# A gate that starts with two units side by side, and a reordered attention prologue

### What does this kernel compute?

```python
x = x + L0(_gn(x), w_in, w_qk, w_out, rel_bias)     # attention, 8 heads of 64, T = 1024
x = x + L1(_gn(x), W, b, threshold)                 # gate

def L0(x, ...):
    xr = einsum('bcft,hc->bhft', x, w_in).reshape(B, h * f, T)
    qk = einsum('bct,dc->bdt', xr, w_qk)            # q and k of each head
    sim = (q @ k.T + bias[rel_bias]) * f ** -0.5
    out = softmax(sim) @ v
    return einsum('bhft,ch->bcft', out, w_out)

def L1(u, W, b, threshold):
    gated = u * sigmoid(einsum('bcnd,ed->bcne', u, W) + b)
    return where(abs(gated) < threshold, 0.0, gated)
```

### What was edited?

1. Way into the gate. Units 0 and 1 run side by side: for each row block k, TensorE takes the products of both as soon as the head of block k is there, and those with the rest one block later. `outproj` and `x1` of chunk 0 go two blocks ahead instead of all at once, in two PSUM banks; `outproj` of chunk 1 comes in unit 2 (four of them) and then one in each unit. Two of the four copies of the attention output out of PSUM (`own_head`) go behind the normalisation of chunk 0.
2. Prologue. The bias rows of heads 0 and 1 are made on POOL (before: head 0 on ACT, head 1 on DVE); the copies of q and k heads of head 1 into `QA` and `KA` are DMAs and no longer made by DVE; `qk_rests` of head 0 come behind the maxima; `qk_rests(1, 0)` before head 0 and `qk_rests(1, 1)` within it; ScalarE mixes the splits of the later weights between those of q and k; the stacked output weights `KN` are made in the first phase.
3. Products without use (`idle_products`, 384 columns of 32 bit, two matmuls in the trace for one): four before the barrier and three behind it, where there were six behind it; two more among the turns; one and four around the first `outproj`, one more before the moments and one in front of each half of the first scores.

```diff
@@ copies of the heads of q and k of head 1 (SyncE)
+            for half in range(2):
+                copy_heads(1, half)
@@ barrier (TensorE)
+            idle_products(bank(0), 4)
             end_phase(pe, 1)
-            idle_products(bank(0), 6)
+            idle_products(bank(0), 3)
@@ way into the gate (TensorE)
-            for k in range(TB):
-                outproj(0, k)
-
-            for n in range(PIECES):
+            idle_products(bank(1), 1)
+            outproj(0, 0)
+            outproj(0, 1)
+            idle_products(bank(1), 4)
+            def first_units(k, l, wp, gp):
+                for e in range(FIRST):
+                    mm = pe.matmul(bank(e), wp[:, k, e * P:(e + 1) * P], gp[0][:, k, :],
+                                   start=(k == 0 and l == 0), stop=(k == TB - 1 and l == 2))
+                    if k == TB - 1 and l == 2:
+                        mm.then_inc(mm_rdy, 1)
+
+            for k in range(TB + 1):
+                if k + 2 < TB:
+                    outproj(0, k + 2)
+                if k < TB:
+                    wait_u_head(pe, k)
+                    first_units(k, 0, WH, GH)
+                    first_units(k, 1, WL, GH)
+                if k:
+                    wait_u_rest(pe, 0, k - 1)
+                    first_units(k - 1, 2, WH, GL)
+
+            for n in range(FIRST, PIECES):
...
                 for k in range(TB):
-                    if k == TB // 2 and cc + 1 < NCH:
-                        outproj(cc + 1, e)
+                    if n == FIRST and k >= TB - 2 - FIRST:
+                        outproj(1, k - TB + 2 + FIRST)
+                    elif k == TB // 2 and FIRST < n < UNITS - TB - 1:
+                        outproj((n + 1) // TB + 1, (n + 1) % TB)
@@ ScalarE, prologue
             qk_heads(0, 0)
+            wqk_head(2)
             qk_heads(0, 1)
-            for h in range(2, NH):
-                wqk_head(h)
+            wqk_head(3)
+            wqk_head(4)
+            qk_heads(1, 0)
+            wqk_head(5)
+            wqk_head(6)
+            qk_heads(1, 1)
+            wqk_head(7)
             load_table(ACT.Exp)
@@ ScalarE, gate
             for k in range(TB):
                 normalise(0, k)
+            own_head(2)
+            own_head(3)
+            normalise(1, 0)
             for n in range(PIECES):
-                if cc + 1 < NCH:
-                    normalise(cc + 1, e)
+                if n + 1 < UNITS - TB:
+                    normalise((n + 1) // TB + 1, (n + 1) % TB)
@@ GpSimd, prologue
+            for h in range(2):
...
+                nc.gpsimd.tensor_scalar(QA[h][MROW:KROWS, :], basemask[MROW:KROWS, :], basea[MROW:KROWS, h:h + 1],
+                                        basec[MROW:KROWS, h:h + 1], ALU.mult, ALU.add).then_inc(base_rdy, 1)
@@ VectorE, prologue
-                if h == 1:
-                    nc.vector.tensor_copy(QA[s][0:64, cols], QB[s][0:64, cols])
-                    nc.vector.tensor_copy(KA[s][0:64, cols], KB[s][64:P, cols])
...
             for u in range(MUSES):
-                if u in (1, 4):
-                    qk_rests(0, u // 4)
+                if u == MUSES - 1:
+                    qk_rests(0, 0)
                 m_read(0, u)
+            qk_rests(0, 1)
             v_sums()
+            qk_rests(1, 0)
@@ VectorE, way into the gate
-            for k in range(1, 4):
-                x1(0, k)
-                if k == 2:
-                    own_rest(1)
+            x1(0, 1)
             for k in range(TB):
                 if k % 2 == 0:
                     head_part(0, k)
                     dve.wait_ge(gh_rdy, k // 2 + 1)
                     nc.vector.tensor_tensor(GL[0][:, k, :], U[0][:, k, :], GH[0][:, k, :], ALU.subtract).then_inc(gl_dve, 1)
-                if k + 4 < TB:
-                    x1(0, k + 4)
+                if k + 2 < TB:
+                    x1(0, k + 2)
+                if k == 4:
+                    own_rest(1)
             for cc in range(2, NCH):
                 own_rest(cc)
+            x1(1, 0)
+            head_part(1, 0)
             for n in range(PIECES):
-                if cc + 1 < NCH:
-                    x1(cc + 1, e)
-                    head_part(cc + 1, e)
+                if n + 1 < UNITS - TB:
+                    x1((n + 1) // TB + 1, (n + 1) % TB)
+                    head_part((n + 1) // TB + 1, (n + 1) % TB)
```

More of the change, by code:

```diff
@@ L57 @@
 YBUFS = 4
+FIRST = 2
 UNITS = NCH * TB
@@ L314, in build @@
             "o_weighted", "last_y_shared", "products_of_y", "products_of_y_summed", "early_moments_summed"))
+        kh_rdy = sem("output_weights_split")
         kn_rdy = sem("stacked_weights")
@@ L382, in wait_rest, with wait_u_head, out_bank @@
                 eng.wait_ge(lo_done, h * (TB - len(POOL_J)) + j + 1 - by_pool)
+        OWN_PAIR = (2, 6)
+        def wait_u_head(eng, k):
+            if k % 2 == 0:
+                eng.wait_ge(gh_rdy, k // 2 + 1)
+            else:
+                eng.wait_ge(gh_act, k // 2 + 1)
+        def out_bank(n):
+            return bank(4 + n % 2) if n < TB else bank(4 + n % 3)
         def wait_u_rest(eng, cc, k):
@@ L614, in _ @@
                             mm.then_inc(xt_bank, 1)
+                    if half == 0 and q < 2:
+                        idle_products(bank(CB), 1)
             def project(h, half, blocks=range(CB)):
@@ L649, in m_use @@
                             pe.wait_ge(qk_lo, h * 2 + half + 1)
-                        if h >= 2:
-                            pe.wait_ge(qk_cp[half], 32 * (h - 1))
+                        if h >= 1:
+                            pe.wait_ge(qk_cp[half], 32 * h)
                     if u == 0:
@@ L684, in scores @@
                     pe.wait_ge(d_ld[s], cur // 2 * 32 + 32)
-                    pe.wait_ge(qk_lo, cur * 2 + 2)
+                    if cur:
+                        pe.wait_ge(qk_lo, cur * 2 + 2)
                 for half in range(2):
+                    if j == 0 and not cur:
+                        idle_products(bank(2), 1)
                     if j == 0:
@@ L691, in scores @@
                             pe.wait_ge(row_rdy, half + 1)
+                            pe.wait_ge(qk_lo, half + 1)
                     wait_turn(pe, prev, cur, 2 * j + half)
@@ L790, in _ @@
                 for k in range(TB):
-                    mm = pe.transpose(bank(2 * b + k // 4)[:, (k % 4) * P:(k % 4 + 1) * P],
+                    mm = pe.transpose(bank(OWN_PAIR[b] + k // 4)[:, (k % 4) * P:(k % 4 + 1) * P],
                                       xrT[:, k, b * P:(b + 1) * P], ident)
@@ L801, in outproj @@
                     pe.wait_ge(on_ld[cc - 1], 6 * 16)
-                if n >= 3:
+                if n == TB:
+                    pe.wait_ge(os_lo, NCH)
+                if n >= TB:
                     pe.wait_ge(x1_done, n - 2)
+                elif n >= 2:
+                    pe.wait_ge(x1_done, n - 1)
                 if cc:
@@ L807, in outproj @@
                     for r in range(2):
-                        mm = pe.matmul(bank(4 + n % 3)[:, r * CH // 2:(r + 1) * CH // 2], oN[2 * (cc - 1) + r][:, k * P:(k + 1) * P],
+                        mm = pe.matmul(out_bank(n)[:, r * CH // 2:(r + 1) * CH // 2], oN[2 * (cc - 1) + r][:, k * P:(k + 1) * P],
                                        KN[:, :, :].rearrange("p f c -> p (f c)"), start=True, stop=True)
@@ L812, in outproj @@
                 for l, part in enumerate((KH, KL)):
-                    mm = pe.matmul(bank(4 + n % 3), oS[:, cc, k * P:(k + 1) * P], part[:, :, :].rearrange("p f c -> p (f c)"),
+                    mm = pe.matmul(out_bank(n), oS[:, cc, k * P:(k + 1) * P], part[:, :, :].rearrange("p f c -> p (f c)"),
                                    start=l == 0, stop=l == 1)
                 mm.then_inc(op_rdy, 1)
-            idle_products(bank(5), 1)
+            idle_products(bank(5), 2)
             pe.wait_ge(mom_rdy, 2)
-            pe.matmul(bank(7)[:, 0:2 * TB], gavg, mom[:, :, :].rearrange("p a k -> p (a k)"),
+            pe.matmul(bank(0)[:, 0:2 * TB], gavg, mom[:, :, :].rearrange("p a k -> p (a k)"),
                       start=True, stop=True).then_inc(gm_rdy, 1)
-            for k in range(TB):
-                outproj(0, k)
-            for n in range(PIECES):
+            idle_products(bank(1), 1)
[19 more added lines that the diff above has]
+            for n in range(FIRST, PIECES):
                 cc, e, a, z = piece(n)
@@ L830, in _ @@
                     pe.wait_ge(gate_rdy, n - 3)
-                elif n % 2 == 0:
-                    pe.wait_ge(os_lo, n + 2)
+                elif n == 2:
+                    pe.wait_ge(os_lo, 2)
                 for k in range(TB):
-                    if k == TB // 2 and cc + 1 < NCH:
-                        outproj(cc + 1, e)
+                    if n == FIRST and k >= TB - 2 - FIRST:
+                        outproj(1, k - TB + 2 + FIRST)
+                    elif k == TB // 2 and FIRST < n < UNITS - TB - 1:
```

(48 more changed lines are left out.)

### Where does the old version spend its time?

The page is one execution under the profiler, slowest core; times in us unless marked ns, Lnnn a source line. Parts: engine busy times, 40 slices in busy tenths (PEclk is TensorE's granted clock), DMA queues, the critical chain, the costliest instruction groups (busy, mean ns, idle before and its releaser), DMA issues.

```text
span 496.7 us, 9724 instructions; the slowest of 8 cores (490.8 to 496.7 us)
## 1 busy us (share of the span) xinstructions
PE 455.2 (92%) x3916; PEld 246.0 (50%) x3916; DVE 358.4 (72%) x543; ACT 313.7 (63%) x450; POOL 189.2 (38%) x143
## 2 busy tenths in 40 slices
PE   0789979879999999999999997799999999999995
PEld 0234346436565656565656565244444444444444
DVE  1397868998898989898989988976654444443234
ACT  2549856969798989888888876833434334332222
POOL 0000025525171818171817680324444434433222
PEclk9989989989999999999999999799999999999999
DMA  7999936000505141423020440131111111111111
GB/s 201 330 335 331 316 109 128 4 7 1 160 16 121 55 110 65 95 81 86 5 74 8 159 182 1 33 85 42 65 42 44 64 44 43 65 42 44 63 44 63
DMA packets 22844, 46.74 MB, mean 94 GB/s; under 512 B 8768, under 2 KB 11328, under 8 KB 21776
## 3 DMA queue, kind: packets, MB, share of 16 engines
q1 hardware_dynamic: 22800, 46.13, 30.4%
HBM read 34.93 MB, written 8.42 MB: 87 GB/s over the span
## 4 chain that ended last, share of the span: by engine, by line
PE 78%; DVE 15%; DMA 4%; issue 1%; ACT 1%; SPq 0%; DVEq 0%; ACTq 0%
PE ps L840 34%; PE ps L627 7%; DVE mxp L1259 5%; PE ps L656 4%; PE ps L696 4%; PE ps L697 4%; DVE area L1276 3%; PE ps L577 3%; PE ps L582 3%; PE ps L720 3%; PE ps L722 2%; DMA xT<-x 2%; PE ps L728 2%; PE ps L701 2%; DMA area<-area 2%; PE ps L545 2%
## 5 line engine op out<-in xcount | busy, mean ns | idle before, releaser
L840 PE MATMUL ps<-area,WH 128*128 128x512 f16 (+1 forms) x528 | 154.7, 376 | 0.0
L840 PE MATMUL ps<-area,WL 128*128 128x512 f16 (+1 forms) x264 | 99.2, 376 | 0.0
L1034 POOL TENSOR_TENSOR area<-area 128x1024 f16<-128x1024 f32 x25 | 54.3, 2173 | 87.4 <-ACT area L957 87.3
L1259 DVE TENSOR_REDUCE mxp<-ps 128x1 f32<-128x512 f32 x128 | 80.1, 679 | 3.3 <-PE ps L660 2.6
L840 PEld LDWEIGHTS ps<-area,WH 128*128 128x128 f16 x528 | 51.9, 98 | 55.5 <-issue 2.2
L957 ACT ACTIVATE area<-area 128x1024 f16<-128x1024 f32 x64 | 67.6, 1057 | 13.5 <-PE ps L728 12.2
L952 ACT ACTIVATE area<-ps 128x512 f32<-128x512 f32 x128 | 68.9, 588 | 8.7 <-PE ps L701 3.9
L1116 POOL TENSOR_TENSOR yT<-xrT,xT 128x512 f32<-128x512 f32 (+1 forms) x32 | 40.1, 1252 | 81.7 <-DVE xrT L1443 81.7
L1276 DVE TENSOR_TENSOR area<-area 128x1024 f16<-128x1024 f32 x39 | 60.1, 1542 | 8.9 <-ACT area L957 8.6
L1441 DVE TENSOR_TENSOR xrT<-area,yT 128x512 f32<-128x512 f32 (+1 forms) x33 | 30.7, 930 | 44.0 <-ACT yT L1008 43.3
L656 PE MATMUL ps<-area 112*128 112x512 f16 x128 | 47.2, 383 | 5.1 <-DVE area L1247 1.9
(11 more groups left out here) (175 smaller groups left out, 785.3 us busy)
## 6 DMA issues: line engine op xcount, KB each, us to landing
xT<-x SPq DMA_DIRECT2D x16, 1024.0 KB, 15.2
xT<-x_own SPq DMA_DIRECT2D x8, 1024.0 KB, 6.8
out<-yT SPq DMA_DIRECT2D x31, 256.0 KB, 2.5
xT<-W SPq DMA_DIRECT2D x8, 512.0 KB, 4.7
WL<-w_qk SPq DMA_DIRECT2D x1, 1792.0 KB, 22.2
area<-bias_vectors SPq DMA_DIRECT2D x16, 96.0 KB, 3.4
area<-area SPq DMA_DIRECT2D x24, 64.0 KB, 2.3
area<-bias_vectors SPq DMA_DIRECT2D x16, 48.0 KB, 6.0
```

The source lines that it names most:

```text
L840: mm = pe.matmul(bank(n % 4)[:, 0:z - a], wp[:, k, e * P:(e + 1) * P], gp[s][:, k, a:z], start=(k == 0 and l == 0), stop=(k == TB - 1 and ...
L1034: nc.gpsimd.tensor_tensor(Plo[j % 2], P32[j % 2], Phi[j % 2], ALU.subtract).then_inc(lo_pool, 1)
L1259: nc.vector.tensor_reduce(mxp[:, i, half:half + 1], MB, AX.X, ALU.max).then_inc(m_free, 1)
```

### How fast was the old version?

| | |
|---|---|
| measured, median of three | 497.72 us |
| the profiled execution | 498.6 us, span of its slowest core 496.7 us |
| PE, DVE, ACT, POOL busy | 92%, 72%, 63%, 38% of the span |
| L840, products of the gate | 792 matmuls of 128x512, 376 ns each as recorded |
| L1259, maxima of a row half (DVE) | 128, 679 ns each |
| L990, `normalise` (ACT) | 32, 812 ns each |
| L957, head of the exponentials (ACT) | 64, 1057 ns each |
| L1276, rest of them (DVE) | 39, 1542 ns each |
| L1034, the same on POOL | 25, 2173 ns each |

### What was predicted before the run?

TensorE was taken to bound the kernel from unit 0 of the gate to the end. 497.7 - 2.5 (gate) - 1.3 (prologue) = 493.9 us, put at 493.7 for earlier prologue turns, range 490.2 to 497.3.

### Did it help?

The edit saved 0.7% of the run time.

| | before | after |
|---|---|---|
| time, median | 497.80 us | 494.06 us |
| ratio to before | | 0.993 (95% interval 0.9916 to 0.9944) |
| slowest core of the profiled execution | 496.7 us | 492.8 us |
| median core of it | 492.5 us | 490.2 us |
| second moments to the end, median of cores | 185.25 us | 182.84 us |

The second moments are the statistics of the norm ahead of the gate, the sums those of the norm ahead of the attention. The two stretches are differences in the traces: from the first matmul of the first norm's statistics (L598, after L615) to the one on the second moments (L819, after L847), and from there to the end of the last VectorE instruction.

What follows compares the result with a forecast made beforehand.

Steps and rivals of the forecast that it cites:

- The pair of units gains 4.5 us: Way into the gate: units 0 and 1 side by side both end about 326 us, where unit 1 ended about 331.3.
- A new wait of 2 us at unit 8: Gate: last rest of chunk 1 comes about 365.4 us, where unit 8 asks for it about 363.3.
- The forecast of 2.5 us: Gate, net: 4.5 us gained by units 0 and 1 side by side, less 2 us of new wait at unit 8.
- If the clock is held by the added products: Way into the gate: condition for units 0 and 1 ending about 326 us; before, granted clock 0.52 from 318 to 323.
- The slow side that I named: Way into the gate: gaps between blocks halve TensorE's clock through both units, taking the 4.5 us; slower by over 0.5%: chance 0.09.
- My 499.5 us: Whole kernel's time if half clock takes the 4.5 us away while the wait at unit 8 and the barrier stay.
- the barrier of 0.4 us: Prologue: four idle products before the barrier delay it by about 0.4 us.
- The prologue gains 1.3 us: Prologue: VectorE loses bias rows (0.55 us) and four copies of 0.28 us, 1.7 us in all; barrier 0.4 us later.
- as TensorE is full behind it: Prologue: reason given for counting 1.3 us as gained, TensorE having no idle time behind the barrier.
- The sum, 493.7 us: Whole kernel: 493.9 us from gate and prologue, with earlier turns of the prologue perhaps adding a little.

### Why was the prediction right in its time, and where a term was wrong?

The main cause of the measured outcome, 494.06 us for 497.80 (ratio 0.993), is that TensorE does the products of unit 1 of the gate in the time in which the blocks of unit 0 arrive, at full clock. With the way into the gate alone changed the kernel took 493.70 us, ratio 0.992 (0.9887 to 0.9953), and the stretch from the second moments to the end was 182.84 us on its cores, as with the whole change, against 185.25 us before.

**The pair of units gains 4.5 us: right in kind, and in size only on the slowest core, 0.9 us too much on the median one.** Counted from the second moments, unit 0 alone ended after 16.6 us in the median core before and the pair ends after 17.9 us, so 24 more matmuls (5.2 us of TensorE's time) cost 1.3 us. Unit 1 had ended after 22.0 us: its output projection started at 19.18, and 0.22 us and half a unit of 2.59 us followed. The pair ends at 20.50 - 2.59 = 17.9 us on every core. That is 4.1 us, of which 0.44 us are two output projections still owed: 3.6 us, 0.9 less than my 4.5, which had those already taken off. The forecast was read from the slowest core, where the clock had cost 1.0 us more; there it comes to 4.6 us. The blocks are not what came sooner: the first was there 2.5 us earlier, but the last rest came after 17.3 us instead of 15.2.

**A new wait of 2 us at unit 8: right in kind, 0.8 us too long.** It is 1.2 us. VectorE's loop turns in 5.14 us as read. Counted from the second moments, unit 8 asks for the rest after 55.8 us (forecast 55.2) and goes on after 57.0 (forecast 57.3). The sum of the gate closes: 4.1 - 0.44 - 1.2 = 2.4 us in the median core, measured 185.25 - 182.84 = 2.4 us, and 3.4 us in the slowest. The forecast of 2.5 us meets the median by luck, as 0.9 us too much for the pair and 0.8 us too much for the wait cancel.

**"If the clock is held by the added products": it has to be, and they hold it.** With six of the seven calls of idle products around the second moments and the first output projections taken out, three cores kept a clock of 1.00 and a stretch of 182.8 us, and five fell to 0.50 and took 184.6 to 185.2 us. With them all eight cores stay at 1.00. The Trainium skill, "TensorE: Matmul & The Clock Gate", section "What's actually happening", says that the same kernel loses a different number of matmuls to the half clock from run to run, as the watch on activity runs free of the kernel. The trace agrees in that eight cores of one program split in two kinds, at 1.00 and 0.50; that the free-running watch is what split them it can't show. The slow side that I named, half clock through both units, so lay in wait on five cores of eight, at 1.8 to 2.4 us and not the whole gain. (My 499.5 us for it does not follow from its terms: the sum of 493.9 without the 4.5 us is 498.4, and the wait of 2.0 and the barrier of 0.4 us on 497.7 are 500.1.) The clock alone is no gain: in the old order one core, with the prologue alone changed, had a clock of 1.00 all through and still took 185.25 us, because unit 0 then waited 1.5 us for its blocks. Idle products in the gaps of the old order, which held the clock at 1.00 on seven cores from 8 us behind the moments on, made the stretch longer, 186.05 us, as the blocks came no sooner and unit 0 started 1.4 us later.

**The prologue gains 1.3 us: wrong, it gains nothing that shows.** The step that failed is that what VectorE saves arrives at the heads, "as TensorE is full behind it". The terms were there: the barrier comes 0.40 us later (3.21 us behind the sums, not 2.81), and the maxima of head 0 still end 1.35 us earlier. But the first split of exponentials starts 34.0 us behind the sums instead of 32.5, and the projections of head 2 after 52.6 instead of 52.9 us, so 0.3 us are left there and none at the second moments. With the prologue alone changed the mean span was 492.7 us for 492.6. I had counted VectorE's instructions and not followed the first scores. Their second half now waits for the rests of q and k (0.77 us behind the idle products) and starts 32.4 us behind the sums on one core, where it was 30.9. With those rests put back among the maxima the wait was gone, but two calls of idle products of about 0.65 us each stood ahead of the scores and the maxima ended later again, so the second half started after 32.3 us and the mean span stayed at 490.2 us. The half clock, which five cores have there, explains at most 0.7 us: the first split starts after 33.65 us on the three cores with the full clock and up to 34.35 us on the others, and cores with the full clock had it after 32.2 to 32.7 us before. What takes the last 0.3 us between head 2 and the second moments, and whether the prologue would gain without the idle products among the scores, wasn't tried and stays open.

**The sum, 493.7 us.** It holds within 0.4 us, with a wrong term in it and a gain on the slowest core that the terms don't hold; that the two about cancel is luck. The median core gained 2.3 us (492.5 to 490.2 in the profiled executions); with the gate alone changed the mean core gained 3.0 (492.6 to 489.6, same chip). The slowest core, which the time is taken from, gained more: 4.0 us in the mean with the gate alone changed, from 495.2 (seven executions) to 491.2 (three). Before, five cores took 185.2 us in the gate's stretch and three took 0.2 to 1.0 us more, where the clock was half from 8 to 12 us behind the moments; after, all are within 0.03 us. From the slowest profiled core to the slowest this stretch alone is 186.23 - 182.84 = 3.4 us shorter. That this is what brings 2.4 to the measured 3.7 us is argued from two traces; no run held it apart.

### What carries over to other kernels?

Where a stage begins on blocks that arrive one by one, and TensorE has less to do for each than it takes to arrive, run two tiles side by side there: here the second cost 1.3 us instead of 5.4, with the clock kept full through the gaps ahead of it. Then look for the loop that feeds the next chunk: here its first gate multiply came 25.1 us behind the second moments instead of 20.0, and 1.2 us of the saved time came back as a wait six turns later. Filler pays only in a gap: two calls of 0.65 us within the products, with others ahead of output projections, made the stretch 0.8 us longer, though they held the clock.

### What was not expected of the hardware?

The first thing: VectorE's multiply of the gate (128x512, 32 bit, both operands in SBUF) takes 0.69 us alone and 1.64 us with a POOL instruction beside it. In the kernel before it came free of POOL once TensorE set the pace; the changed kernel stays in step with POOL, as in these rows of the timelines, first of before:

```profile
401.01 1.15 POOL L1104 TENSOR_TENSOR area<-area 128x512 f16<-128x512 f32 x1 [0.68 <-DVE area L1417]
402.24 0.69 DVE L1441 TENSOR_TENSOR xrT<-area,yT 128x512 f32<-128x512 f32 x1 [1.31 <-ACT yT L1008]
```

and of after:

```profile
404.56 1.15 POOL L1177 TENSOR_TENSOR area<-area 128x512 f16<-128x512 f32 x1 [0.64 <-DVE area L1492]
404.63 1.64 DVE L1517 TENSOR_TENSOR xrT<-area,yT 128x512 f32<-128x512 f32 x1
```

All such multiplies together went from 30.7 to 45.3 us in the two slowest cores. The Trainium skill, "GPSIMD Engine Reference", section "Specifications", says that GpSimd shares its SBUF interfaces with VectorE and that they contend when a VectorE instruction has two SBUF inputs, as this one has; the trace agrees, and its price here is 0.95 us a turn. The loop of 5.14 us holds it, so turns without it would have had unit 8's rest there in time (an estimate: six turns of 0.95 us are 5.7 us, 1.2 us needed); that wasn't tried.

The second thing: with most idle products ahead of the pair taken out, two cores did the same 8 matmuls in the first 5 us, 2.04 and 2.47 us busy, and had clocks of 1.00 and 0.50 in the next 3 us. A gap's price is no fixed number. In the old order a fallen clock cost five cores nothing, as unit 0 waited for blocks anyway; with two units side by side it cost 1.8 to 2.4 us.
